# Another table of priority offsets for the list scheduler of a four-layer attention and mixture-of-experts kernel

## The edit

The dictionary `LEAD` has other entries. An offset belongs to a kind of step, or to a kind with layer and tile; it is added to the priority and to nothing else. The graph of steps, the guessed durations and the code of each step stay. Sixteen entries stay as they were, six have another value, five go and ten come.

```diff
 LEAD = {
-        "c_kept": -5.3, ("down", 0, 1): -1.6, ("down", 1, 0): -3.8, "down": -4.7, ("exps", 2, 0): 3.0, ("exps", 3, 1): -5.7,
-        "exps": -50.7, "forward_turn": 5.0, "gates": 10.1, "kept": 18.1, "keys": -51.2, "maxima": -20.5, "out": 11.9,
-        ("project", 4, 0): -37.0, "project": 45.6, ("query_rows", 1, 0): -1.8, ("query_rows", 2, 0): 21.3, "rest": 14.0,
-        "scaled": 3.8, ("scores_t", 0, 0): 2.2, ("scores_t", 1, 0): 12.8, "shift_rows": 35.7, ("sums", 2, 0): -17.2,
-        ("up", 0, 0): -15.5, ("up", 1, 0): -4.8, ("up", 2, 0): -35.0, ("up", 3, 0): 11.4,
+        "c_kept": -16.1, ("down", 0, 1): -8.7, ("down", 1, 0): -3.8, ("down", 1, 1): -47.3, ("down", 2, 0): 6.5,
+        ("down", 2, 1): 2.8, "down": -4.7, ("exps", 3, 1): -5.7, "exps": -50.7, "forward_turn": 5.0, "gates": 10.1,
+        "gates_turn": -4.1, "inputs": -4.3, "kept": 18.1, "keys": -51.2, "maxima": -24.7, "out": 11.9, "own_key_rows": 14.7,
+        ("project", 4, 0): -37.0, "project": 45.6, "rest": 14.0, "scale": 17.5, ("scores_t", 0, 0): 4.2,
+        ("scores_t", 1, 0): 25.2, ("scores_t", 2, 1): 1.6, "shift_rows": 35.7, "summed": -6.1, ("sums", 1, 1): 9.9,
+        ("sums", 2, 0): -17.2, ("up", 0, 0): -15.5, ("up", 1, 0): -4.8, ("up", 2, 0): -11.6,
 }
```

## The computation

```python
x = x + attention_0(norm(x), ctx)
x = x + experts_0(norm(x))          # 128 -> 512 -> 128, 8 experts, router picks 2
x = x + attention_1(ctx, norm(x))   # its own roles of x and ctx, staircase mask
x = x + experts_1(norm(x))          # gated, 128 -> 352 -> 128
x = x + attention_2(norm(x), ctx)   # two masks
x = x + experts_2(norm(x))          # gated, 128 -> 256 -> 128
x = x + attention_3(norm(x), ctx, ctx)
x = block_3(norm(x))   # convolution, self-attention, norm, experts 128 -> 512 -> 128, norm
```

## The kernel as it stood

| what | before |
|---|---|
| median of 3 runs | 288.31 us |
| time of the profiled execution | 287.08 us |
| span of its slowest core | 285.1 us (the others 280.2 to 284.2) |
| TensorE matmul busy | 265.8 us, 93% |
| of it warm-up and filler, L1418 | 34.7 us, 116 instructions |
| VectorE busy | 187.9 us, 66% |
| ScalarE busy | 162.8 us, 57% |
| GpSimd busy | 64.8 us, 23% |
| granted TensorE clock, mean of the core | 0.994 of full speed |

### Its profile

How to read it: one execution, slowest core, us unless ns; L and a number is a source line. 1 busy time by engine, 2 the same in 40 slices (tenths; PEclk the granted TensorE clock), 3 DMA queues, 4 the chain that set the end, 5 groups by cost and what they waited for, 6 DMA issues and landing times.

```text
span 285.1 us, 8541 instructions; the slowest of 8 cores (280.2 to 285.1 us)
## 1 busy us (share of the span) xinstructions
PE 265.8 (93%) x3246; PEld 196.8 (69%) x3246; DVE 187.9 (66%) x604; ACT 162.8 (57%) x345; POOL 64.8 (23%) x163
## 2 busy tenths in 40 slices
PE   7895999899999998999999999999999997999993
PEld 3633765899887656999885545899845663644893
DVE  2697396776468993556889584578799924663223
ACT  2836678766666579324345748633547872462561
POOL 8163112215002018302211011405021102020200
PEclk9999799999999999999999999999999999999999
DMA  3059688986472820000257000000460000000000
GB/s 90 0 181 240 205 219 144 218 302 99 156 229 69 254 82 2 2 1 2 60 163 244 36 2 2 2 3 0 154 216 2 2 2 5 0 2 0 2 2 9
DMA packets 11527, 24.29 MB, mean 85 GB/s; under 512 B 2608, under 2 KB 6336, under 8 KB 11200
## 3 DMA queue, kind: packets, MB, share of 16 engines
q1 hardware_dynamic: 11200, 23.62, 30.1%
q10 hardware_dynamic: 288, 0.13, 0.2%
HBM read 21.32 MB, written 2.42 MB: 83 GB/s over the span
## 4 chain that ended last, share of the span: by engine, by line
PE 67%; DVE 14%; issue 8%; ACT 4%; POOL 3%; DMA 2%; SPq 1%; POOLq 0%; DVEq 0%; ACTq 0%
PE PS L1608 19%; PE PS L1619 12%; DVE NM L1199 10%; PE PS L1556 9%; PE PS L1536 5%; PE PS L1516 4%; PE PS L1533 3%; PE PS L1488 2%; PE PS L1418 2%; DMA M<-in_mask 2%; ACT PT L1006 2%; PE PS L1565 2%; PE PS L1462 1%; ACT KOPS L962 1%; PE PS L1578 1%
## 5 line engine op out<-in xcount | busy, mean ns | idle before, releaser
L1006 ACT ACTIVATE PT<-PS 128x1024 f32<-128x1024 f32 (+2 forms) x72 | 66.5, 948 | 18.5 <-PE PS L1536 14.9
L1199 DVE TENSOR_REDUCE NM<-PS 128x1 f32<-128x512 f32 (+1 forms) x96 | 55.7, 634 | 9.0 <-PE PS L1516 8.7
L1608 PE MATMUL PS<-XNT,W 128*128 128x128 f32 (+1 forms) x384 | 49.3, 276 | 0.2 <-ACT XNT L962 0.2
L1619 PE MATMUL PS<-W,H 128*128 128x128 f32 (+1 forms) x352 | 49.2, 279 | 0.0
L1608 PEld LDWEIGHTS PS<-XNT,W 128*128 128x128 f32 (+1 forms) x384 | 45.4, 187 | 1.2 <-issue 1.2
L1619 PEld LDWEIGHTS PS<-W,H 128*128 128x128 f32 (+1 forms) x352 | 43.6, 191 | 2.2 <-issue 1.5
L1556 PE MATMUL PS<-PT,V 128*32 128x128 f32 (+3 forms) x1088 | 36.4, 273 | 1.2 <-ACT PT L1006 0.9
L1418 PE MATMUL PS<-WARM 128*128 128x512 bf16 x116 | 34.7, 402 | 1.5 <-DVE WARM L1120 1.4
L1030 ACT ACTIVATE H<-PS,C 128x128 f32<-128x128 f32 x96 | 27.8, 370 | 12.5 <-PE PS L1608 6.3
L1556 PEld LDWEIGHTS PS<-PT,V 128*32 128x32 f32 x1088 | 27.2, 110 | 7.5 <-issue 2.7
L1035 ACT ACTIVATE HG<-PS 128x256 f32<-128x256 f32 x40 | 15.1, 384 | 29.3 <-PE PS L1608 25.7
(11 more groups left out here) (192 smaller groups left out, 333.8 us busy)
## 6 DMA issues: line engine op xcount, KB each, us to landing
W<-in_we SPq DMA_DIRECT2D x16, 512.0 KB, 4.6
W<-in_we SPq DMA_DIRECT2D x8, 544.0 KB, 4.4
W<-in_we SPq DMA_DIRECT2D x8, 384.0 KB, 4.2
k_rows<-KPARTS SPq DMA_DIRECT2D x6, 192.0 KB, 4.6
KOPS<-k_rows SPq DMA_DIRECT2D x6, 192.0 KB
WA<-in_wattn SPq DMA_DIRECT2D x4, 256.0 KB, 9.1
k_rows<-KPARTS SPq DMA_DIRECT2D x6, 128.0 KB, 4.4
KOPS<-k_rows SPq DMA_DIRECT2D x6, 128.0 KB
```

Source lines behind the costliest of these rows:

```text
L1006: act.activation(o, x, ACT.Exp, scale=SCALE).then_inc(*ends("exps"))
L1199: dve.tensor_reduce(m, x, AX.X, ALU.max).then_inc(*ends("maxima"))
L1608: ins = pe.matmul(o[0:z, tile(2 * i + j)], W[:, wslot(l, e), w:w + z], x, start=True, stop=True)
L1619: ins = pe.matmul(bank("y", l, t, e)[:, 0:P], H[0:z, v % 4, j, :], W[0:z, wslot(l, e), w:w + P], start=(c == 0), stop=(c == last_chunk(l)) ...
```

## Forecast, written ahead of the run

The prediction took TensorE's waiting and filler time, winnable only in the attentions, as what can change. Its terms summed as 288.3 - 1.6 - 0.5 + 0.4 = 286.6 us, with a range of 283.3 to 290.5 us.

## Timing with the edit

Slower: a run takes 0.58% more time than it did.

With the other table the kernel takes 289.11 us (median of 22 runs), beside 287.87 us for the kernel before on the same chips (22 runs). The ratio is 1.0058, 95% interval 1.0034 to 1.0083: slower by 1.0 to 2.4 us. The ratio and its interval leave out the few executions in which one half of the chip ran markedly slower at a lower clock. The execution that the profile shows took 290.4 us, its slowest core 288.4 us.

What follows compares the result with a forecast made beforehand.

Steps and rivals of the forecast that it cites:

- the experts' stretches cannot pay: Experts' stretches: TensorE matmul-busy 33.00 of 33 and 40.00 of 40 us, so a new order only trades useful matmuls.
- the first tile of experts 2 is finished sooner: 205 to 235 us: attention 3 of the first tile lays its reductions under the second tile's matmuls, winning 1.6 us.
- The 6.6 us of filler and idle time: TensorE from 205 to 235 us: 1.35 + 5.23 us hold no work; a quarter was taken as winnable.
- attention 1 gives 0.5 us: 85 to 112 us: earlier scores_t and sums may take 0.5 us from the 2.40 us of TensorE filler.
- the down offset of -47.3 for layer 1 is worth nothing: Second tile's down, acting where attention 2 follows: given nothing, as TensorE is busy 29.65 of 30 us from 152 us.
- waits from wrong guesses cost 0.4 us: Places where the guessed durations are wrong: waits put at 0.4 us against the gains.
- The strongest way to the other side: Attention 2: late down of layer 1 delays second-tile sums, masked reductions bunch on VectorE; losing 3 us gives about 291 us.

## Looking back

### Why the prediction was wrong

The forecast was a gain of 1.7 us; the kernel became 1.0 to 2.4 us slower. The main cause of the slowdown is the sequence of steps that the new table gives from the end of the third expert layer (experts 2) through the attention behind it (attention 3). With that sequence put behind the unchanged first 178 us the kernel took 289.99 us beside 287.88 us (ratio 1.0102, 1.0049 to 1.0155), and in its trace the end came 1.78 us later (median of the eight cores, five of them within 0.03 us of it; counted, as all such differences here, from the end of attention 0). With the old sequence put back behind the new first part the end came 0.02 us later than before, where the full change has 0.66 us; its time, 288.73 us beside 287.88 us, shows no measurable difference.

In that stretch VectorE has to be fed with scores all the time: between the first and the last reduction of attention 3 it is idle 0.76 us before and 2.11 us after (1.05 us with the old sequence put back, 1.98 us with the new one alone), and these reductions take 23.05 us before and 24.68 us after. The reductions wait 2.0 us for scores where they waited 0.5 us; at the longest wait the scores stand in TensorE's list behind a matmul that waits for ScalarE and 1.08 us of others.

This is not the only way to lose there: with the one entry of +2.8 for down of the third expert layer's second tile put into the old table, VectorE was idle 1.10 us only, and the end still came 2.75 us later, through exponentials that finished 3.26 us later.

The Trainium skill ("TensorE: Matmul & The Clock Gate", "Architectural detail: the array is 16× 32×32, not 1× 128×128") states that TensorE's queue can pull weight loads ahead of matmuls in flight, while ScalarE and VectorE keep strictly to their order. The trace does not contradict it, and does not test it: in the 0.90 us without work ahead of 215.82 us VectorE took nothing further down its list, but that something there was ready is not shown.

Point by point:

- *That the experts' stretches cannot pay, as TensorE has no gap there.* This held for the two stretches it was said of. TensorE is busy 33.00 of 33 and 40.00 of 40 us before, and 33.00 and 39.98 us after on a core with full clock; experts 1 took the same time to 0.01 us. Experts 2 did end 1.33 us sooner, but with work of attention 3 put behind it, and that gain was lost again.
- *That the first tile of experts 2 is finished sooner, through its up going from -35 to -11.6 and its down to +6.5, and that attention 3 then lies better under the second tile: 1.6 us, a quarter of the time in which TensorE did no work.* This is the step that failed. Set alone in the old table, the value for up changes not one place in any engine's order; -35 and -11.6 win and lose the same ties. The value for down, set alone, does move 31 places, for an end that the scheduler itself puts 0.64 us later; it was not run. Tile 0 of experts 2 was done 0.61 us earlier, 0.40 us of it already won by the end of attention 1. From there to the end of attention 3 it then lost 1.8 us (0.61 us early to 1.19 us late) instead of winning 1.6 us. The 6.6 us of filler and idle time from 205 to 235 us were read as room, but they are TensorE's: VectorE, whose row of reductions spans 23.05 us there, had 0.76 us left to win in it.
- *That attention 1 gives 0.5 us.* Right in size, and in part by luck: it was done 0.40 us earlier, and 1.0 us of filler went there, but the earlier `scores_t` that was named for it had no part. The same 0.40 us came with the entries for the early part (`down` of layer 0 tile 1, `inputs`, `sums` of attention 1, `query_rows`, `scaled`) alone.
- *That the down offset of -47.3 for layer 1 is worth nothing.* The stretch it acts on came out even: attention 2 was done as early (0.40 us) as attention 1. Set alone in the old table the entry moves no place in any order; taken out of the new one it moves 204, and what that costs wasn't run.
- *That waits from wrong guesses cost 0.4 us.* Too small. The order is as good as the guessed durations, and these were too kind to every new order: by the scheduler's own guesses the new table ends 1.08 us earlier, the traces say 0.66 us later, so wrong guesses cost 1.74 us. All six orders that differ from before were 0.6 to 1.7 us worse than guessed (down(2,1) is the entry of +2.8, the early entries are those named above, the last two are the kernels with the sequence swapped at 178 us):

```
                                     guessed   measured end, us against before
the change                            -1.08    +0.66
without down(2,1)                     +0.46    +1.40
before + down(2,1)                    +1.54    +2.75
before + early entries                +0.82    +2.15
after, then before's sequence         -0.58    +0.02
before, then after's sequence         +0.63    +1.78
```

- *The strongest way to the other side, masked reductions of attention 2 that bunch up on VectorE and cost 3 us,* was seen in the wrong attention: attention 2 ended 0.40 us earlier. It was the reductions of attention 3, which have no mask, that fell behind, and not by bunching but by waiting for scores.

What stays open: the traces show 0.66 us on undisturbed cores, the timed runs 1.0 to 2.4 us on the slowest core. The order is the same up to 53 us and the clock falls no more often, so the rest, 0.3 to 1.7 us by the interval, is not explained; the lowest tenth of the cores' spans moved by 0.8 us, the median of the slowest cores by 1.4 us. Each trace is one execution. How much of the loss comes through the new banks and how much through the order alone was not separated either. The kernel with the old sequence put back had banks of its own and came out even, which speaks for the order.

### What to carry to other kernels

A table of priorities for a list scheduler has no local meaning: an entry may change nothing (-35 to -11.6), or, alone, cost four times what the whole table costs (2.75 against 0.66 us), and an early gain reshuffles a later stage that had been good (the end came 2.15 us later after 0.40 us had been won). Ask for each stage which engine has no idle time left, here VectorE with 0.76 us, and count room on that engine, not filler on TensorE. And distrust a guessed gain of 0.4% from a search over guesses: keep the order of a stage that is known to be good, as a sequence, and search only the rest. Here that kept the loss out (0.02 us) but won nothing.

### What the runs showed of the hardware

TensorE stood still in the middle of a step, where no semaphore is waited for, at the same instruction in core after core, for 0.5 to 1.9 us. From the timeline of TensorE, core 7 after and core 2 after:

```profile
25.94 0.46 PE L1537 MATMUL PS<-QOP,KOPS 51*128 51x128 bf16 x10 [0.66 <-DVE NM L1200]
27.74 0.34 PE L1537 MATMUL PS<-QOP,KOPS 51*128 51x128 bf16 x6 [1.35 <-issue]
```

```profile
26.64 0.62 PE L1537 MATMUL PS<-QOP,KOPS 51*128 51x128 bf16 x16 [0.66 <-DVE NM L1200]
```

The sixteen matmuls of one `scores_t` ran through on core 2 and broke after ten on core 7 for 1.35 us; the longest such stop in the traces before was 1.89 us. In all nine cores that stopped there, in two traces before and one after, it was after the tenth. A second place is the first router matmul, 2.45 us on core 7 after, 1.91 us at most in the two traces before. What stopped it was not tested. The granted clock fell after both stops on core 7 (not after every stop: core 1 after stopped 1.07 us at the first place and kept it), while it stayed at 1.00 on core 4 of the same execution (windows 26 to 36 and 48 to 58 us, core 7, then core 4):

```profile
26.00:36.00 10.00, 8.65 (x122) 5.53 (x124) 4.95 (x10) 5.64 (x9) 1.16 (x6) 0.83 0.76 239
48.00:58.00 10.00, 7.35 (x72) 6.70 (x73) 5.17 (x25) 5.50 (x14) 1.67 (x1) 0.83 1.02 272
```

```profile
26.00:36.00 10.00, 9.83 (x172) 6.79 (x172) 7.93 (x16) 7.96 (x14) 1.72 (x8) 1.00 0.72 222
48.00:58.00 10.00, 10.00 (x87) 9.71 (x86) 8.25 (x35) 7.51 (x25) 2.80 (x3) 1.00 1.01 278
```

A mean of 0.83 over 10 us is a part of the stretch at 1.2 GHz, half of the full 2.4 GHz, and the rest at full clock. The Trainium skill ("TensorE: Matmul & The Clock Gate", "What's actually happening") names the same two levels for an idle and a busy array. Core 7 ended attention 0 at 59.1 us and core 4 at 52.4 us. The two stops are 3.8 us of that difference. The other 2.9 us are within what a mean clock of 0.83 over 10 us can cost twice, an estimate of at most 1.7 us each. So most of the 7 us by which the spans differ within one execution, ten times the 0.66 us in question, arises before attention 0 ends; the medians of the steps' ends counted from there, in contrast, repeat to 0.01 us.
